# First attention of an eight-core layer stack: each head of a pair gets its own 64 rows of the TensorE array for the score matmuls

## The chip, the cores and the metric

One Trainium2 chip; the program runs on all 8 of its cores (two dies of four). Every core computes the first attention and the first feed-forward block in full; the later layers are split over the cores. The metric is the device time of the slowest core, in microseconds (us). TensorE (PE in the profile) multiplies a stationary operand, which a separate instruction loads (PEld, LDWEIGHTS), by a moving one, into PSUM. VectorE is DVE, ScalarE is ACT, GpSimd is POOL, and SP issues most of the transfers.

## The reference, cut to what matters

The input is 2048 tokens of 256 numbers. The first layer is causal attention with 16 heads of 16 numbers each:

```python
qkv = jnp.einsum('bsd,od->bso', x, w_project)          # x: layernormed, 2048 x 256
q, k, v = ...                                          # each 16 heads x 2048 x 16
att = jnp.einsum('bhqd,bhkd->bhqk', q, k) / math.sqrt(HEAD_DIM)
att = jnp.where(causal, -1e9, att)
att = jax.nn.softmax(att, axis=-1)
out = jnp.einsum('bhqk,bhkd->bhqd', att, v)            # then w_out, layernorm, residual
```

A quantised feed-forward block, a second attention (own rows of each core only) and a mixture of experts follow. The change touches none of them.

## The kernel before

`layers` runs the stages one behind the other, each in a block of its own, so that a stage starts when every engine has issued all of the stage before. `first_projections` makes queries and keys, each as a high part and a low part (so that two one-pass products come close to a full-precision one), and stores them to a DRAM tensor `split_qk`. `Operands.load` brings one pair of heads back from there into SBUF, into one of two slots. It is called for pairs 0 and 1 at the end of `first_projections`, by SP (L766 for the keys, L771 for the queries), and for the later pairs from `narrow_attention`.

The operands of a pair before: 96 rows (partitions), `ROWS = 3 * PART`, where `PART` is 32: the 16 numbers of the one head and the 16 of the other. The keys stand there as high, low, high, both heads together. The queries stand as high, high, low, once for each head, and in the copy for head h the 16 rows of the other head are zero. So one product over 96 rows is (high key x high query + low key x high query + high key x low query) for one head. Four more rows (96 to 99) are ones in `keys`, and in `queries` they hold the high and low part of the negated row maximum, two rows for each head: with them one product over 100 rows gives score minus maximum.

`narrow_attention` works on 32 units: unit k is pair p of heads (8 pairs) and query block qi (4 blocks of 512 queries). Its work is a list of steps that `NarrowSteps` writes out once; all engines walk the same list. The kinds of step:

- X (L1157): one head's scores of 128 queries against up to 512 keys, into a bank of M, only to find row maxima. 640 of these. VectorE takes the maximum (L1258). On the diagonal (c == qi, 256 of the 640) the matmul has 256, 256, 384 or 512 columns, and a bfloat16 matmul of 128 columns with the causal mask is added into the same bank (L1161).
- R (L1168): the maxima of a unit are turned into rows. ScalarE and VectorE split them, and SP sends them into the extra rows of `queries` (L1094). 32 of these.
- S (L1179): for 128 keys the scores against 512 queries, one matmul for each head, into two banks of S. ScalarE takes the exponential of both (L1232). 320 steps, 640 matmuls; on the diagonal 512, 384, 256 and 256 columns.
- PV (L1199): for two S steps and two heads, values times exponentials, in four groups of 32 columns of the array, in float32 (each matmul is two instructions in the trace). 160 of these. A first matmul with zeros (L1190) clears the bank at each unit's start.
- W (L1208): the sums of a unit are turned back and VectorE divides (L1281, L1283). 32 of these.

X, R and W share the three banks of M, the ring: `slot` makes TensorE wait for `s_free` until the item three places back was read by VectorE. S has two buffers of two banks, and O one bank, so that all 8 banks of PSUM are in use.

The order of the list: `NarrowSteps` goes through 160 double steps s (two S steps each). In each it puts S, some X, S, some X, the PV of two double steps earlier (`LAG`), then the rest of the new X. `goal` says how many X are placed: from the fourteenth to the twenty-sixth double step on, 4 in each, until all 640 are placed some 12 double steps before the end. `cut` and `rest` say how many go where: of 4, one behind the first S, two behind the second, one behind the PV. A W stands behind the PV and X of one step later. So the usual order is S X S X X PV X. The pattern repeats with each pair of heads (20 double steps, 80 X).

Of the kernel before, what the change touches and what calls it, by code (L numbers as in the profile page):

```python
# [6 lines left out]
F32 = mybir.dt.float32  # L7
F32R = mybir.dt.float32r
# [6 lines left out]
P = 128  # L15
T = 2048
# [3 lines left out]
TQ = 512  # L20
# [713 lines left out]
class Operands:  # L734
# [6 lines left out]

    HD = D // HEADS
    PART = 2 * HD
    ROWS = 3 * PART
    LOADED = 9 * 16

    STAGES = 4

    def __init__(self, nc, ctx, split):
        sb = lambda n, s, d: ctx.enter_context(nc.sbuf_tensor(n, s, d))  # L750
        self.split = split
        self.keys, self.queries = sb("keys", [P, 2, T], F32R), sb("queries", [P, 2, 2, T], F32R)
        self.wH, self.wL = (sb(n, [P, C, 4 * D], F32R) for n in ("projectH", "projectL"))
        self.s_store = [ctx.enter_context(nc.semaphore(f"store{i}")) for i in range(self.STAGES)]
        self.s_ops = [ctx.enter_context(nc.semaphore(f"ops{i}")) for i in range(2)]

    def clear(self, pool, signal):
        pool.memset(self.queries[:].rearrange("p r h t -> p (r h t)").bitcast(F32), 0.0).then_inc(signal, 1)
        pool.wait_ge(signal, 1)
        pool.memset(self.keys[:].rearrange("p r t -> p (r t)")[self.ROWS:P].bitcast(F32), 1.0).then_inc(signal, 1)  # L760

    def load(self, sp, p):
        slot, done = p % 2, self.s_ops[p % 2]
        mine = slice(p * self.PART, (p + 1) * self.PART)
        for r, part in enumerate((0, 1, 0)):
            sp.dma_start(self.keys[r * self.PART:(r + 1) * self.PART, slot, :].bitcast(F32),  # L766
                         self.split[part, 1, mine, :]).then_inc(done, 16)
        for r, part in enumerate((0, 0, 1)):
            for h in range(2):
                at, head = r * self.PART + h * self.HD, p * self.PART + h * self.HD  # L770
                sp.dma_start(self.queries[at:at + self.HD, slot, h, :].bitcast(F32),  # L771
                             self.split[part, 0, head:head + self.HD, :]).then_inc(done, 16)

    def stored(self, eng, e):

# [203 lines left out]
class NarrowSteps:  # L979
# [11 lines left out]
    def __init__(self):  # L991
        self.units = [(p, qi) for p in range(PAIRS) for qi in range(NQ)]
        double = [(k, jj) for k, (_, qi) in enumerate(self.units) for jj in range(2 * (qi + 1))]
        maxima, until = [], []
        for k, (_, qi) in enumerate(self.units):
            maxima += [("X", k, qi * BQ + i, c, h) for i in range(BQ) for c in range(qi + 1) for h in range(2)]
            until.append(len(maxima))
        first = [n for n, (k, jj) in enumerate(double) if jj == 0]

        steps, late = [], {}  # L1000
        done, turned, before = 0, 0, 0
        for s in range(len(double) + self.LAG + 2):
            near = [until[k] for k, at in enumerate(first) if at <= s + self.LEAD]
            goal = min(len(maxima), max(near[-1], min(4 * s + 50, done + 5)))
            new, settled, before, done = maxima[done:goal], before, done, goal
            cut, rest = (len(new) + 2) // 4, 3 * len(new) // 4
            if s < len(double):
                k, jj = double[s]

                while turned < len(self.units) and (until[turned] <= settled or turned == k):  # L1010
                    if until[turned] > before:
                        steps += new
                        new, cut, rest = [], 0, 0
                    steps.append(("R", turned))
                    turned += 1
                steps += [("S", k, 2 * jj)] + new[:cut] + [("S", k, 2 * jj + 1)] + new[cut:rest]
                new = new[rest:]
            if 0 <= s - self.LAG < len(double):
                k, jj = double[s - self.LAG]
                steps.append(("PV", k, jj))  # L1020
                if jj == 2 * self.units[k][1] + 1:
                    late[s + 1] = k
            steps += new
            if s in late:
                steps.append(("W", late.pop(s)))
        steps += [("W", k) for k in late.values()]
        self.steps, self.at, self.count = steps, {}, {}
        for s in steps:
            kinds = [s[0]] + ["ring"] * (s[0] in "XRW")
            kinds += ["diagonal"] * (s[0] == "S" and s[2] // BQ == self.units[s[1]][1])  # L1030
            for kind in kinds:
                self.at[kind, s] = self.count.get(kind, 0)
                self.count[kind] = self.at[kind, s] + 1
        self.last = {}
        for s in steps:
            if s[0] in ("X", "S", "PV"):
                self.last[s[0], s[1]] = s


def narrow_attention(nc, sh, ops, V):  # L1040
# [7 lines left out]
    HD, PART, ROWS = ops.HD, ops.PART, ops.ROWS  # L1048
    keys, queries = ops.keys, ops.queries
    RING = 3  # L1050
    VC = HD + 1
    with ExitStack() as ctx:
        sb = lambda n, s, d: ctx.enter_context(nc.sbuf_tensor("n_" + n, s, d))
# [11 lines left out]
        causalB = sb("causalB", [P, P], BF16)  # L1065
        M = ctx.enter_context(nc.psum_tensor("n_M", [P, RING, TQ], F32))
        S = ctx.enter_context(nc.psum_tensor("n_S", [P, 2, 2, TQ], F32))
# [3 lines left out]
        s_ring, s_free, s_high = sem("ring"), sem("free"), sem("high")  # L1071
# [13 lines left out]
        with nc.Block() as block:  # L1085
            @block.sync
            def _(sp):
                def max_rows(k):
                    p, qi = plan.units[k]
                    sp.wait_ge(s_free, plan.at["ring", ("R", k)] + 1)  # L1090
                    for h in range(2):
                        for x in range(2):
                            at = ROWS + 2 * h + x
                            sp.dma_start(queries[at:at + 1, p % 2, h, qi * TQ:(qi + 1) * TQ].bitcast(F32),  # L1094
                                         rows[h * BQ:(h + 1) * BQ, k % 2, x, :].bitcast(F32)).then_inc(s_row[k % 2], 16)


                for e in range(NQ * 4 - ops.STAGES, NQ * 4):
                    ops.stored(sp, e)
                for step in plan.steps:  # L1100
                    if step[0] == "R":
                        max_rows(step[1])
                    elif step[0] == "PV" and step[2] == 0 and step[1] % NQ == 1 and 2 <= step[1] // NQ + 1 < PAIRS:
                        p = step[1] // NQ + 1

                        scored(sp, NQ * (p - 1) - 1)
                        ops.load(sp, p)
# [31 lines left out]
            def _(pe):  # L1139
                def slot(step):  # L1140
                    e = plan.at["ring", step]
                    if e >= RING:
                        pe.wait_ge(s_free, e - RING + 1)
                    return M[:, e % RING, :]

                pe.wait_ge(s_masks, 1)
                for step in plan.steps:
                    kind = step[0]
                    if kind == "X":
                        _, k, i, c, h = step  # L1150
                        p, qi = plan.units[k]
                        out = slot(step)
                        ops.loaded(pe, p)
                        width = (i % BQ + 1) * P if c == qi else TQ

                        wide = max(width, 2 * P)
                        m = pe.matmul(out[:, 0:wide], queries[0:ROWS, p % 2, h, i * P:(i + 1) * P],  # L1157
                                  keys[0:ROWS, p % 2, c * TQ:c * TQ + wide], start=True, stop=(c < qi),
                                  skip_group_check=True)
                        if c == qi:  # L1160
                            m = pe.matmul(out[:, width - P:width], sh.identB[:], causalB[:], start=False, stop=True,  # L1161
                                      skip_group_check=True)
                        m.then_inc(s_ring, 1)
                    elif kind == "R":
                        k = step[1]
                        out = slot(step)
                        pe.wait_ge(s_neg, k + 1)
                        pe.transpose(out[0:2 * BQ, 0:P], negmax[:, k % 2, :], sh.ident[:]).then_inc(s_ring, 1)  # L1168
                    elif kind == "S":
                        _, k, j = step  # L1170
                        p, qi = plan.units[k]
                        n, at = plan.at["S", step], min(offset(k, j), TQ - 2 * P)
# [3 lines left out]
                        if n >= 2:  # L1176
                            pe.wait_ge(s_exp, n - 1)
                        for h in range(2):
                            m = pe.matmul(S[:, n % 2, h, at:TQ], keys[0:ROWS + 4, p % 2, j * P:(j + 1) * P],  # L1179
                                          queries[0:ROWS + 4, p % 2, h, qi * TQ + at:(qi + 1) * TQ], start=True, stop=True)  # L1180
                        m.then_inc(s_scores, 1)
                    elif kind == "PV":
                        _, k, jj = step
# [908 lines left out]
```

## Time and profile before

| | us |
|---|---|
| median of 3 timed runs | 1451.59 (1449.63 to 1460.06) |
| span of the profiled execution, slowest core (5) | 1449.0 |
| the other cores of that execution | 1442.8 to 1447.6 |
| `narrow_attention` in it, from its first X to its last score matmul | 83.9 to about 624 |
| a pair of heads in the steady pattern | 63.7 |

The profiled execution's span is 2.6 us under the median and 0.6 us under the lowest timed run. The profile names an engine, a line of the kernel, what is written and read, and how long it took. A matmul's duration runs from its start to a modelled end, so matmuls that follow each other overlap, and what one costs is read from the starts of successive ones.

### The profile page before, as it was taken

To read this page: it belongs to the slowest core of one execution; us is meant where nothing else is said; L and a number is where in the kernel's file an instruction comes from. 1 tells how busy PE (TensorE), PEld (TensorE's weight loads), DVE (VectorE), ACT (ScalarE), POOL (GpSimd) and SP (SyncE) were. 2 spreads that over 40 slices of the span, in tenths; PEclk is the share of its full clock that TensorE was granted. 3 is DMA by queue.
4 is the path that set the end of the run, shared out by engine and by line. 5 is a ranking of instruction groups with operands and counts; after the bars stand their busy time and mean duration, and the time that the engine had idled before them with its cause. 6 is when DMAs were issued, how large, how long until landed. Compare 5 with 4: busy or idle time off the path is not lost. (4 is left out here: it accounts for less than half of the span.)

```text
span 1449.0 us, 21975 instructions; the slowest of 8 cores (1442.8 to 1449.0 us)
## 1 busy us (share of the span) xinstructions
PE 1278.3 (88%) x7928; PEld 948.7 (65%) x7928; DVE 921.5 (64%) x1758; ACT 698.9 (48%) x1104; POOL 233.6 (16%) x249
## 2 busy tenths in 40 slices
PE   2858999999999999964999847999999999996786
PEld 2734555555555555453888746888888888886676
DVE  4347787777877777445555564665665665664586
ACT  3412655555565555745222363544544544544454
POOL 3010011101101010012000030210210210211574
PEclk9957999999999999995999968999999999998799
DMA  3750020201202020011100002101101101003840
GB/s 95 196 116 1 2 45 2 45 16 31 45 2 45 2 45 2 1 52 44 22 23 23 1 1 67 33 1 33 34 1 34 33 2 33 9 0 117 225 142 8
DMA packets 39926, 59.01 MB, mean 41 GB/s; under 512 B 9419, under 2 KB 32781, under 8 KB 37389
## 3 DMA queue, kind: packets, MB, share of 16 engines
q1 hardware_dynamic: 39821, 57.61, 16.0%
q8 instruction: 67, 1.10, 0.3%
q14 instruction: 38, 0.31, 0.1%
HBM read 48.61 MB, written 8.72 MB: 40 GB/s over the span
## 5 line engine op out<-in xcount | busy, mean ns | idle before, releaser
L1258 DVE TENSOR_REDUCE n_pieces<-n_M 128x1 f32<-128x512 f32 (+3 forms) x640 | 368.3, 607 | 107.9 <-PE n_M L1157 61.2
L1157 PE MATMUL n_M<-keys,queries 96*128 96x512 f32 (+2 forms) x640 | 247.2, 429 | 17.1 <-DVE n_causalB L1243 16.7
L1157 PEld LDWEIGHTS n_M<-keys,queries 96*128 96x128 f32 x640 | 125.7, 199 | 148.7 <-DVE n_pieces L1258 118.3
L1179 PE MATMUL n_S<-queries,keys 100*128 100x512 f32 (+2 forms) x640 | 198.2, 394 | 10.2 <-DMA queries<-n_rows 9.6
L1232 ACT ACTIVATE N<-n_S 128x1024 f32<-128x1024 f32 (+3 forms) x160 | 135.0, 894 | 103.5 <-PE n_S L1179 103.5
L1232 ACT ACTIVATE X<-n_S 128x1024 f32<-128x1024 f32 (+3 forms) x160 | 134.7, 893 | 77.9 <-PE n_S L1179 77.9
L1179 PEld LDWEIGHTS n_S<-queries,keys 100*128 100x128 f32 x640 | 110.2, 195 | 30.4 <-DMA queries<-n_rows 10.3
L1466 POOL TENSOR_TENSOR w_valuesL<-w_vt,w_valuesH 128x512 fp32r<-128x512 f32 x32 | 41.5, 1296 | 297.9 <-ACT w_valuesH L1616 297.9
L1199 PE MATMUL n_O<-X,Y 128*32 128x512 f32 (+3 forms) x640 | 78.8, 545 | 0.0
L1199 PE MATMUL n_O<-N,Y 128*32 128x512 f32 (+3 forms) x640 | 78.0, 540 | 0.0
L1484 PE MATMUL w_TR<-w_vH,xH 128*128 128x256 f32 x256 | 73.7, 288 | 4.7 <-DVE w_ptL L1710 4.7
L1133 POOL TENSOR_SCALAR_AFFINE_SELECT N<-N 128x256 f32<-128x256 f32 x64 | 25.2, 406 | 323.4 <-ACT N L1232 323.4
L1585 ACT ACTIVATE w_probs<-w_probs,w_negmax 128x1024 f32<-128x1024 f32 (+1 forms) x32 | 50.6, 1581 | 49.5 <-DVE w_probs L1703 49.5
L1672 DVE SCALAR_TENSOR_TENSOR w_keysL<-w_TR,w_bk,w_keysH 128x512 fp32r<-128x512 f32 x64 | 48.1, 751 | 41.0 <-ACT w_keysH L1601 40.8
L1827 POOL TENSOR_TENSOR e_wL<-e_wS,e_wH 128x768 fp32r<-128x768 f32 x33 | 63.1, 1925 | 62.8 <-ACT e_wH L1897 62.8
L1484 PE MATMUL w_TR<-w_vH,xL 128*128 128x256 f32 x256 | 72.4, 283 | 0.0
L1484 PE MATMUL w_TR<-w_vL,xH 128*128 128x256 f32 x256 | 72.4, 283 | 0.0
L1616 ACT CAST w_valuesH<-w_vt 128x512 fp32r<-128x512 f32 x64 | 38.6, 618 | 67.0 <-DVE w_vt L1689 67.0
L550 ACT ACTIVATE sg_f<-AB_f 128x512 f32<-128x512 f32 x32 | 19.2, 599 | 100.4 <-PE AB_f L498 100.4
L1601 ACT ACTIVATE w_keysH<-w_TR,w_bk 128x512 fp32r<-128x512 f32 x64 | 44.0, 688 | 41.0 <-PE w_TR L1484 41.0
L641 DVE TENSOR_TENSOR mid_f<-sg_f,AB_f 128x512 f32<-128x512 f32 x32 | 22.0, 687 | 64.6 <-ACT sg_f L550 64.4
L1161 PE MATMUL n_M<-n_causalB,identB 128*128 128x128 bf16 x256 | 61.5, 240 | 0.0
(251 smaller groups left out, 3168.7 us busy)
## 6 DMA issues: line engine op xcount, KB each, us to landing
split_qk<-f_stage SPq DMA_DIRECT2D x32, 256.0 KB, 5.1
e_wS<-in_expert_weights SPq DMA_DIRECT2D x4, 1920.0 KB, 22.3
keys<-split_qk SPq DMA_DIRECT2D x24, 256.0 KB, 4.5
queries<-split_qk SPq DMA_DIRECT2D x48, 128.0 KB, 6.7
X<-in_L_attn_x SPq DMA_DIRECT2D x8, 512.0 KB, 8.4
e_wS<-in_expert_weights SPq DMA_DIRECT2D x2, 1536.0 KB, 13.9
e_gate<-gates SPq DMA_DIRECT2D x4, 704.0 KB, 20.1
queries<-n_rows SPq DMA_DIRECT2D x128, 2.0 KB
```

Source lines behind the costliest of these rows:

```text
L1157: m = pe.matmul(out[:, 0:wide], queries[0:ROWS, p % 2, h, i * P:(i + 1) * P], keys[0:ROWS, p % 2, c * TQ:c * TQ + wide], start=True, stop= ...
L1161: m = pe.matmul(out[:, width - P:width], sh.identB[:], causalB[:], start=False, stop=True, skip_group_check=True)
L1179: m = pe.matmul(S[:, n % 2, h, at:TQ], keys[0:ROWS + 4, p % 2, j * P:(j + 1) * P], queries[0:ROWS + 4, p % 2, h, qi * TQ + at:(qi + 1) * T ...
L1199: m = pe.matmul(O[r:r + 32, at:TQ], vp[:, p % 2, j, h, :], probs[plan.at["S", ("S", k, j)] % len(probs)][:, h, at:TQ], start=False, stop=( ...
L1232: act.activation(probs[n % len(probs)][:, :, at:TQ], S[:, n % 2, :, at:TQ], ACT.Exp)\
L1258: dve.tensor_reduce(pieces[:, k % 2, h, i % BQ, c:c + 1], src[:, 0:width], AX.X, ALU.max)\
L1466: pool.tensor_tensor(vL[:, 2 * n:2 * n + 2, :], vt[:, n % VRING], vH[:, 2 * n:2 * n + 2, :], ALU.subtract).then_inc(s_vl[0], 1)
L1484: m = pe.matmul(out, x, y, start=(n == 0), stop=(n == len(passes) - 1))
L1585: act.activation(row(u, s), row(u, s), ACT.Exp, scale=-1.0, bias=negmax[:, u % 4, 2 * s:2 * s + 1], accum_out=sums[:, u % 4, s:s + 1]).the ...
L1601: act.activation(kH[:, u % 2, part * TQ:(part + 1) * TQ], src, ACT.Identity, bias=bias["k"][:, u:u + 1]).then_inc(s_high, 1)
L1672: dve.scalar_tensor_tensor(kL[:, u % 2, ts], src, bias["k"][:, u:u + 1], kH[:, u % 2, ts], ALU.add, ALU.subtract).then_inc(s_free, 1)
L1827: pool.tensor_tensor(wL[:, e % SLOTS, :], wS[:, e, :], wH[:, e % SLOTS, :], ALU.subtract)\
```

## The change

Each head of a pair has its own half of the array rows: head h's three parts of 16 rows stand in partitions 64h to 64h + 47, in `keys` and `queries` alike, and no zero rows are left. An X matmul goes over 48 rows, an S matmul over 50 (the last two: ones against that head's maxima). X is issued for both heads together: TensorE waits for the slots of both, issues both matmuls, then on the diagonal both mask matmuls. `LOADED` goes from 9 to 12 transfers for a pair, each of 128 KB (before three of 256 KB and six of 128 KB). In the list, X comes in even numbers: of 4, two behind the first S, none behind the second, two behind the PV. The start of the list may place 6 in a double step, before 5. So the usual order becomes S XX S PV XX.

```diff
     PART = 2 * HD
-    ROWS = 3 * PART
-    LOADED = 9 * 16
+    ROWS = 3 * HD
+    SIDE = P // 2
+    LOADED = 12 * 16
...
-        self.keys, self.queries = sb("keys", [P, 2, T], F32R), sb("queries", [P, 2, 2, T], F32R)
+        self.keys, self.queries = sb("keys", [P, 2, T], F32R), sb("queries", [P, 2, T], F32R)
...
     def clear(self, pool, signal):
-        pool.memset(self.queries[:].rearrange("p r h t -> p (r h t)").bitcast(F32), 0.0).then_inc(signal, 1)
-        pool.wait_ge(signal, 1)
-        pool.memset(self.keys[:].rearrange("p r t -> p (r t)")[self.ROWS:P].bitcast(F32), 1.0).then_inc(signal, 1)
+        for h in range(2):
+            late = slice(h * self.SIDE + P // 4, (h + 1) * self.SIDE)
+            pool.memset(self.keys[:].rearrange("p r t -> p (r t)")[late].bitcast(F32), 1.0).then_inc(signal, 1)
+
+    def side(self, t, h, extra=0):
+
+        return t[h * self.SIDE:h * self.SIDE + self.ROWS + extra]
 
     def load(self, sp, p):
         slot, done = p % 2, self.s_ops[p % 2]
...
+        for h in range(2):
+            mine = slice((2 * p + h) * self.HD, (2 * p + h + 1) * self.HD)
+            for r, part in enumerate((0, 1, 0)):
+                at = h * self.SIDE + r * self.HD
+                sp.dma_start(self.keys[at:at + self.HD, slot, :].bitcast(F32),
+                             self.split[part, 1, mine, :]).then_inc(done, 16)
+            for r, part in enumerate((0, 0, 1)):
+                at = h * self.SIDE + r * self.HD
+                sp.dma_start(self.queries[at:at + self.HD, slot, :].bitcast(F32),
+                             self.split[part, 0, mine, :]).then_inc(done, 16)
...
-            goal = min(len(maxima), max(near[-1], min(4 * s + 50, done + 5)))
+            goal = min(len(maxima), max(near[-1], min(4 * s + 50, done + 6)))
             new, settled, before, done = maxima[done:goal], before, done, goal
-            cut, rest = (len(new) + 2) // 4, 3 * len(new) // 4
+            cut, rest = (len(new) + 4) // 8 * 2, len(new) // 4 * 2
...
                         _, k, i, c, h = step
+                        if h:
+                            continue
                         p, qi = plan.units[k]
-                        out = slot(step)
+                        outs = [slot(("X", k, i, c, h)) for h in range(2)]
...
-                        m = pe.matmul(out[:, 0:wide], queries[0:ROWS, p % 2, h, i * P:(i + 1) * P],
-                                  keys[0:ROWS, p % 2, c * TQ:c * TQ + wide], start=True, stop=(c < qi),
-                                  skip_group_check=True)
-                        if c == qi:
-                            m = pe.matmul(out[:, width - P:width], sh.identB[:], causalB[:], start=False, stop=True,
+                        for h in range(2):
+                            m = pe.matmul(outs[h][:, 0:wide], ops.side(queries, h)[:, p % 2, i * P:(i + 1) * P],
+                                      ops.side(keys, h)[:, p % 2, c * TQ:c * TQ + wide], start=True, stop=(c < qi),
                                       skip_group_check=True)
-                        m.then_inc(s_ring, 1)
+                            if c < qi:
+                                m.then_inc(s_ring, 1)
+                        for h in range(2 if c == qi else 0):
+                            pe.matmul(outs[h][:, width - P:width], sh.identB[:], causalB[:], start=False, stop=True,
+                                      skip_group_check=True).then_inc(s_ring, 1)
...
                         for h in range(2):
-                            m = pe.matmul(S[:, n % 2, h, at:TQ], keys[0:ROWS + 4, p % 2, j * P:(j + 1) * P],
-                                          queries[0:ROWS + 4, p % 2, h, qi * TQ + at:(qi + 1) * TQ], start=True, stop=True)
+                            m = pe.matmul(S[:, n % 2, h, at:TQ], ops.side(keys, h, 2)[:, p % 2, j * P:(j + 1) * P],
+                                          ops.side(queries, h, 2)[:, p % 2, qi * TQ + at:(qi + 1) * TQ],
+                                          start=True, stop=True)
```

## Rows read from the trace of the kernel before

**Rows 1.** The page: busy tenths in 40 slices of 36.2 us, and the granted clock.

```profile
span 1449.0 us, 21975 instructions; the slowest of 8 cores (1442.8 to 1449.0 us)
...
PE   2858999999999999964999847999999999996786
...
PEclk9957999999999999995999968999999999998799
```

**Rows 2.** Windows: length, busy PE, PEld, DVE, ACT, POOL, PEclk, DMA share, GB/s.

```profile
194.00:257.70 63.70, 63.70 (x397) 34.98 (x397) 49.76 (x97) 36.81 (x49) 6.87 (x17) 1.00 0.15 26
...
84.00:129.60 45.60, 35.35 (x98) 20.75 (x98) 28.50 (x56) 6.55 (x9) 2.87 (x8) 0.50 0.20 43
129.60:626.00 496.40, 494.63 (x3042) 268.31 (x3038) 367.31 (x712) 289.49 (x376) 52.24 (x130) 1.00 0.11 21
```

**Rows 3.** Who waited for whom, 84 to 626 us: us in total, times, longest.

```profile
PEld n_M L1157 <- DVE n_pieces L1258: 118.3, 179, 0.8
...
DVE n_pieces L1258 <- PE n_M L1161: 38.7, 88, 1.3
```

**Rows 4.** All reduces of the stage, from the page: count, busy us, mean ns, idle.

```profile
L1258 DVE TENSOR_REDUCE n_pieces<-n_M 128x1 f32<-128x512 f32 (+3 forms) x640 | 368.3, 607 | 107.9 <-PE n_M L1157 61.2
```

**Rows 5.** Timeline, 400 to 403.3 us: start, duration, engine, line, tiles, count, [idle before].

```profile
400.12 4.38 DVE L1258 TENSOR_REDUCE n_pieces<-n_M 128x1 f32<-128x512 f32 x7 [0.55 <-PE n_M L1157]
...
400.39 0.63 PE L1157 MATMUL n_M<-keys,queries 96*128 96x512 f32 x2
...
400.86 0.63 PE L1179 MATMUL n_S<-queries,keys 100*128 100x512 f32 x2
...
401.57 0.19 PEld L1157 LDWEIGHTS n_M<-keys,queries 96*128 96x128 f32 x1 [0.28 <-DVE n_pieces L1258]
401.99 0.16 PEld L1199 LDWEIGHTS n_O<-X,Y 128*32 128x32 f32 x8 [0.24 <-issue]
...
402.56 0.19 PEld L1157 LDWEIGHTS n_M<-keys,queries 96*128 96x128 f32 x1 [0.41 <-DVE n_pieces L1258]
...
402.90 0.20 PEld L1157 LDWEIGHTS n_M<-keys,queries 96*128 96x128 f32 x1
...
403.26 0.10 PEld L1161 LDWEIGHTS n_M<-n_causalB,identB 128*128 128x128 bf16 x1 [0.15 <-issue]
...
403.30 0.71 PE L1179 MATMUL n_S<-queries,keys 100*128 100x512 f32 x2
```

**Rows 6.** Timeline, 391.9 to 396.8 us: a PV, and what follows one.

```profile
391.91 0.16 PEld L1199 LDWEIGHTS n_O<-N,Y 128*32 128x32 f32 x8 [0.23 <-ACT X L1232]
...
392.91 0.19 PEld L1157 LDWEIGHTS n_M<-keys,queries 96*128 96x128 f32 x1 [0.84 <-DVE n_pieces L1258]
...
393.02 1.09 PEld L1208 LDWEIGHTS n_M<-n_collapse,Y 128*128 128x128 f32 x8
...
393.45 0.69 DVE L1258 TENSOR_REDUCE n_pieces<-n_M 128x1 f32<-128x512 f32 x1 [0.92 <-PE n_M L1157]
...
396.40 0.19 PEld L1157 LDWEIGHTS n_M<-keys,queries 96*128 96x128 f32 x1 [0.84 <-DVE n_pieces L1258]
...
396.51 0.42 PEld L1179 LDWEIGHTS n_S<-queries,keys 100*128 100x128 f32 x2
396.74 0.63 PE L1179 MATMUL n_S<-queries,keys 100*128 100x512 f32 x2
```

**Rows 7.** A reduce that frees a bank (timeline, 401.1 to 401.4 us).

```profile
400.82 0.69 DVE L1258 TENSOR_REDUCE n_pieces<-n_M 128x1 f32<-128x512 f32 x1
```

**Rows 8.** Timeline, SP, 71 to 76 us: the load of pair 0.

```profile
71.60 1.26 SPq L766 DMA_DIRECT2D keys<-split_qk  x3
72.90 2.72 SPq L771 DMA_DIRECT2D queries<-split_qk  x6
```

**Rows 9.** Timeline at the stage's start, at the lower clock: successive diagonal X.

```profile
84.78 0.35 PEld L1157 LDWEIGHTS n_M<-keys,queries 96*128 96x128 f32 x1
...
85.24 0.35 PEld L1157 LDWEIGHTS n_M<-keys,queries 96*128 96x128 f32 x1
```

More of the change, by code:

```diff
@@ L757, in clear @@
     def clear(self, pool, signal):
-        pool.memset(self.queries[:].rearrange("p r h t -> p (r h t)").bitcast(F32), 0.0).then_inc(signal, 1)
-        pool.wait_ge(signal, 1)
-        pool.memset(self.keys[:].rearrange("p r t -> p (r t)")[self.ROWS:P].bitcast(F32), 1.0).then_inc(signal, 1)
+        for h in range(2):
[3 more added lines that the diff above has]
+        return t[h * self.SIDE:h * self.SIDE + self.ROWS + extra]
     def load(self, sp, p):
         slot, done = p % 2, self.s_ops[p % 2]
[L764 to L772, printed above, removed]
+        for h in range(2):
[8 more added lines that the diff above has]
+                             self.split[part, 0, mine, :]).then_inc(done, 16)
     def stored(self, eng, e):
@@ L1092, in max_rows @@
                         for x in range(2):
-                            at = ROWS + 2 * h + x
-                            sp.dma_start(queries[at:at + 1, p % 2, h, qi * TQ:(qi + 1) * TQ].bitcast(F32),
+                            at = h * ops.SIDE + ROWS + x
+                            sp.dma_start(queries[at:at + 1, p % 2, qi * TQ:(qi + 1) * TQ].bitcast(F32),
                                          rows[h * BQ:(h + 1) * BQ, k % 2, x, :].bitcast(F32)).then_inc(s_row[k % 2], 16)
```

## The prediction

> **What bounds the kernel now.** I read the page's slices first. TensorE is busy throughout slices 4 to 17, the first attention, at full clock [rows 1]. The windows make that exact: from 129.6 to 626 us it is busy 494.6 of 496.4 us, while VectorE is busy 367 and ScalarE 289 [rows 2]. The pattern repeats: a pair of heads takes 63.7 us, and five more windows of that length look like the one shown [rows 2]. So TensorE sets the pace, and its time for a pair is what the change can move. The waits come next: TensorE's loads wait 118 us for VectorE's maxima (a bank of the ring that isn't free), and VectorE waits for TensorE in turn [rows 3]. Most of the first is only late on paper, since a PV still runs beneath; but it says that the ring of three is near its limit. That is the place to look at, because VectorE's work stays: 640 reductions of 0.607 us on the mean [rows 4].
>
> **Prices before, from the timelines.** X and S of 512 columns follow each other 0.235 us apart (two in 0.47 us, from 400.39 to 400.86) [rows 5]. From an X's load to the next PV's load are 0.42 us (401.57 to 401.99), so leaving for the PV costs 0.19 over 0.235 [rows 5]. A PV is 1.00 us from its load to the next X's load, and 0.57 us where its columns are few (the last of a unit) [rows 5, 6]. Behind it the first X's load isn't hidden: X load to S load 0.11 us, to the S matmul 0.34 us [rows 6]. From an X's load to VectorE's start are 0.54 us (392.91 to 393.45) [rows 6]. A full reduction takes 0.69 us; seven in a row take 4.38 us, thus 0.615 apart [rows 5]. One that ends at 401.51 releases the X load at 401.57: 0.06 us [rows 5, 7]. A diagonal X of 512 columns with its mask takes 0.36 us, 0.12 more than without (402.90 to 403.26) [rows 5].
>
> **What the change takes from TensorE.** For a pair of heads, X and S are 160 matmuls with 71,680 columns (widths by the code, 56 of 512, 8 of 384 and 16 of 256 for each kind). If the two halves of the array run at once, half of the columns and half of the 0.02 us around each matmul go: 71,680 columns at 0.213 us for 512 are 29.9 us, half is 15.0, and 80 x 0.02 is 1.6. So 16.6 of 63.7 us are on offer. That halves work side by side rests on one row: eight PV instructions in four column groups of 512 columns are through in 1.00 us, where one after the other at 0.235 us they would take 1.9 at least [rows 6]. For row groups no row of the trace shows it, so I bound a pair of matmuls between 0.235 and 0.47 us and take 0.235.
>
> **What takes its place.** The new order is S XX S PV XX, and a pair of X waits until *both* its banks are free. With three banks, the second bank is that of the first X of the pair just before. Follow a full step from the load of the XX behind a PV, at 0. VectorE starts on its first maximum at 0.54 and frees it at 0.54 + 0.69 + 0.06 = 1.28. TensorE has issued the S long before, at 0.11 + 0.235 + 0.235 = 0.6, and stands idle for some 0.7 us; behind the waiting X stand S and PV, which nobody else may issue. At 1.28 the second XX loads (exposed again: 0.34 to the S matmul), then S and the way to the PV 0.42, then the PV 1.00. The step is 1.28 + 0.76 + 1.00 = 3.04 us. TensorE is idle for a quarter of it, and VectorE too waits some 0.5 us behind each PV. The saved matmul time turns into a wait for a bank.
>
> Diagonal pairs gain less still. The two masks go over all 128 rows and stand behind both X. I price the block: load 0.11, stream 0.15 (mean of 352 columns), leaving the halves 0.19 (as for the PV; bounds 0.10, what the mask's load waits now, and 0.25), two masks 0.13, back 0.08 (bounds 0 and 0.25), then S and the way to the PV 0.42: 1.08 us in place of 0.76.
>
> The Trainium skill has a rule that speaks against the change (TensorEngine Tiling (Array Packing), Key Properties): a change of tiling mode, other than of the tile, drains the array. The 0.19 us from X to PV agree. By that rule every mask, R and W would now pay it both ways, which would put the way back at about 0.19 in place of 0.08 and the result some 10 us higher; with no drain at the masks the result would be some 22 us lower, as rival 1 has it.
>
> **The sum over the 20 steps of a pair** (D: diagonal; lower case: others; the XX behind the PV first):
> - xx S xx S, 3 of these, 3.04 each: 9.1
> - the same with a W between, 3 of these: here two ring items stand ahead, so the second X's bank must be freed, 0.6 later: 3.64 each: 10.9. The W (8 loads in 1.09 us [rows 6]) fits in the wait
> - xx S DD S, 7 of these: 1.28 + 1.08 + 1.00 = 3.36 each: 23.5
> - the same with an R, 2 of these: 3.96 each, since the R takes a bank: 7.9
> - xx DD S S: 3.60; DD W R S DD S: 4.43; DD S DD S 3.28; DD R S xx S 3.41; DD S xx S 2.96 (reductions of a diagonal X: 0.49 us on the mean, as the 607 ns of all 640 need with 0.69 for the full ones [rows 4]): 17.7
>
> Together 69.1. The short PVs take off 4 x 0.43, narrow S 0.6: 66.8. The same kind of sum made for the kernel before (48 X at 0.235, 32 diagonal ones at 0.25, S 16.5, PVs 18.3, ways 6.0, W, R and zeros 4.9) gives 65.0 where 63.7 were measured, so I take 1.3 off: 65.5, which is 1.8 us more for a pair than before. From 129.6 to where the X end at 596 us are 466 us, 7.3 pairs: +13 us.
>
> **Around it.** SP issues 24 transfers for pairs 0 and 1 in place of 18, 0.45 us each (six in 2.72) [rows 8], and the stage's block waits for SP: +2.7 us. The bytes stay the same; later loads have slack of several steps, as no load is late now. At the start the clock is at 0.50 [rows 2] and a diagonal X takes 0.46 us [rows 9]; two cost 0.9 now, while a pair that waits for a bank, loads, streams, drains and masks takes some 1.3. Eight such blocks, less 0.4 each for four plain pairs, and small gaps for the rest: +3 us. At the end twelve steps have no X: ScalarE's two exponentials, 2.0 us, are as long as TensorE's work there, so only about 1 us is gained. The memsets that go or shrink lie in the stage before, long before the loads. Sum: 13 + 2.7 + 3 - 1 = +18 us. From the profiled 1449.0 that is 1467; the median of the runs stands 2.6 above, so 1469.
>
> **Rivals.**
> 1. *Mode changes are free and loads are hidden* (faster). Then the diagonal's 0.19 goes from 16 blocks and the 0.11 behind each PV from 20 steps: 65.5 - 3.0 - 2.2 = 60.3, 3.4 under before; x 7.3 is -25, +5 around it: 1432. For it: the PV's eight loads start within 0.16 us [rows 6]. Against it: each change to and from the PV costs now. If PV's own drain went too, 1405. Chance 0.26.
> 2. *About equal.* Half of these costs appear: 62.5 to 64.5 for a pair, 1445 to 1460. Chance 0.18.
> 3. *The halves don't run at once* (slower; the change doesn't do what it says). The first S hides in the wait for the bank (0.11 + 0.47 + 0.47 is 1.05, under 1.28), the second XX and S don't: 0.47 in a plain step, some 0.4 on the mean. 20 x 0.4 = 8 us a pair, x 7.3 is +58: 1527. It decides from 0.3 us for a matmul pair. Chance 0.08.
> 4. *The clock falls* (slower). TensorE would stream for about half of a step, before three quarters. From 84 to 129.6 us it worked 35 of 45.6 us and had 0.50 (1.2 GHz) all the time [rows 2]. A step at that level costs some 1.6 us more; if a quarter of 160 steps fell there, +64: 1533. Against it: with PVs in the mix it is at 1.00 (2.4 GHz) without a gap. Chance 0.05.
> 5. *The whole 16.6 us for a pair arrive*, down to VectorE's 49.8 us [rows 2]: 14 x 7.3 = 100 less, 1350. It needs a fourth bank, and there is none. Chance 0.03.
>
> **How the numbers follow.** My forecast, the wait for the bank with paid mode changes, has 0.40. It lies between 1455 and 1490 by the bounds of the diagonal's terms; a fifth of it falls within 1%. One per cent, 14.5 us, is about what a measurement of this kernel can tell from no change. Faster: rivals 1 (nine tenths of it) and 5, 0.27. Slower: 0.32 of mine, rivals 3 and 4, and a little, 0.46. Within: the rest, 0.27. The range goes from 1428, leaving out rival 5 and the far part of 1, to 1528.
>
> **What would show it.** Right: the pairs of X and S start within 0.02 us of each other; a pair of heads takes 64 to 67 us; in a step TensorE stands idle some 0.5 to 0.7 us behind the first S, waiting for the maxima; VectorE's busy share in the stage stays at about 0.75; the stage starts 2.7 us later. Wrong: a period under 62 us, second matmuls that start 0.2 us late, or a clock under 1.00 after 130 us.

## The result and the profile after

The changed kernel takes 1634.88 us (median of 5 runs, 1623.44 to 1674.73) against 1451.01. The ratio is 1.1245, with a 95% interval from 1.1197 to 1.1293: 12% slower. I had forecast 1469 with a range to 1528, so the sign was right and the size was not. Some executions of an eight-core program run with one die's cores at a lower clock than the other's; the ratios leave these out, the medians don't.

The page of the kernel after, to set beside [rows 1] (there are again 40 slices, now of 40.5 us):

```profile
span 1621.7 us, 21681 instructions; the slowest of 8 cores (1599.4 to 1621.7 us)
...
PE   3647989898989889998938998589999999999686
...
PEclk9855695959575785766878999799999999999799
```

TensorE is still nearly always busy. What is new stands in the last line: after the fourth slice the granted clock was 9 all through the attention, and now it goes up and down between 5 and 9. The windows (columns as in [rows 2]) give it exactly:

```profile
247.00:284.00 37.00, 35.11 (x142) 12.25 (x142) 15.45 (x34) 14.04 (x17) 1.63 (x4) 0.50 0.01 2
285.00:308.00 23.00, 19.24 (x133) 7.46 (x133) 18.54 (x35) 13.62 (x18) 3.25 (x8) 1.00 0.00 1
...
137.00:788.00 651.00, 588.81 (x2954) 224.78 (x2956) 360.59 (x711) 293.06 (x367) 52.08 (x126) 0.69 0.11 16
309.30:391.30 82.00, 73.69 (x393) 27.94 (x392) 48.50 (x96) 38.46 (x49) 7.06 (x17) 0.75 0.15 20
```

From the first PV to near the end of the stage the clock is 0.69 on the mean, where [rows 2] had 1.00. It has two levels: 37 us at 0.50 (1.2 GHz), then 23 us at 1.00 (2.4 GHz). A pair of heads takes 82.0 us in this stretch, against 63.7. VectorE's reductions take 606 ns on the mean, as before (607 [rows 4]); in the 37 us at the lower level it is busy for 15 and waits for TensorE, in the 23 us at the higher one for 18.5. So TensorE has slowed down, and VectorE has not:

```profile
L1269 DVE TENSOR_REDUCE n_pieces<-n_M 128x1 f32<-128x512 f32 (+3 forms) x640 | 361.2, 606 | 281.6 <-PE n_M L1166 186.2
```

All of the loss is in this stage: it begins at 86.6 us in place of 83.9, and its last W loads at 801.2 in place of 624.2, 177 us later, while the span grew by 172.7.

SP has the eight groups of three loads that the change asks for, before the last stores:

```profile
71.46 1.25 SPq L773 DMA_DIRECT2D keys<-split_qk  x3
72.76 1.34 SPq L777 DMA_DIRECT2D queries<-split_qk  x3
...
82.43 1.83 SPq L818 DMA_DIRECT2D split_qk<-f_stage  x4
```

The 24 loads take 0.46 us each, 11.0 us together; the 18 before took 8.2 (71.60 to 79.81). The stores behind them start 2.6 us later, and the first X 2.7, as foretold.

Now one step at the full clock, in the timeline, to set beside [rows 5] and [rows 6]:

```profile
321.63 0.19 PEld L1166 LDWEIGHTS n_M<-keys,queries 48*128 48x128 f32 x2 [0.84 <-DVE n_pieces L1269]
...
321.97 0.40 PE L1189 MATMUL n_S<-queries,keys 50*128 50x512 f32 x2
322.16 2.45 DVE L1269 TENSOR_REDUCE n_pieces<-n_M 128x1 f32<-128x512 f32 x4 [0.28 <-PE n_M L1166]
...
322.93 0.21 PEld L1166 LDWEIGHTS n_M<-keys,queries 48*128 48x128 f32 x2 [1.00 <-DVE n_pieces L1269]
...
323.97 0.16 PEld L1210 LDWEIGHTS n_O<-X,Y 128*32 128x32 f32 x8 [0.24 <-issue]
...
324.96 0.19 PEld L1166 LDWEIGHTS n_M<-keys,queries 48*128 48x128 f32 x2 [0.83 <-DVE n_pieces L1269]
```

Two S matmuls of 512 columns last 0.40 us together. In the kernel before two lasted 0.63 us [rows 5], thus one some 0.40 (0.63 less the 0.235 between starts). So the halves do run at once. VectorE starts 0.53 us behind the load (I had 0.54), the second X loads at 1.30 (1.28), the diagonal block and S take 1.04 (1.08), the PV 0.99 (1.00). The step is 3.33 us, and I had 3.36. A step with two diagonal X pairs (PV, DD S DD S; 3.32 us at full clock in this trace) falls on the lower level at 258.18 us:

```profile
258.18 0.29 PEld L1166 LDWEIGHTS n_M<-keys,queries 48*128 48x128 f32 x2 [1.66 <-issue]
...
261.45 0.20 PEld L1210 LDWEIGHTS n_O<-X,Y 128*32 128x32 f32 x8 [0.33 <-issue]
...
263.32 0.29 PEld L1166 LDWEIGHTS n_M<-keys,queries 48*128 48x128 f32 x2 [1.66 <-issue]
```

It takes 5.14 us, its PV 1.87. All 20 kinds of step occur at both levels on one core or another of this execution. At the lower one each takes 1.4 to 2.6 us more, 1.8 on the mean: 103.3 us for a pair of heads in place of 67.0.

Those 67.0 us come together like this. Of the 20 kinds of step 16 occur at full clock on the slowest core. They add up to 53.2 us; my walk, with its 1.3 not yet taken off, gives 53.2 for these. The other four occur at full clock on core 4 (from 401.71 us) and core 7 (439.79 to 450.07 us): 3.58, 3.34, 3.30 and 3.65 us, 13.9 together where the walk has 13.6. So a pair is 3.3 us over before at the same clock, +24 us in 7.3 pairs. With 2.7 for the loads and 6.5 that the stage's start lost besides (the first PV comes at 137.5 us in place of 128.3), some 33 us of the 173 are the order's and the loads'. The other 140, an estimate by difference, are the clock's: the experiments had to say what takes it.

### The profile page after: what moved, and what is told of

It reads as the page before. It is cut to its first block and busy times, and to the rows that moved or that the text cites. A ratio compares the mean times of both kernels' runs of the same rounds, so it can differ in the third digit from the quotient of the medians.

```text
span 1621.7 us, 21681 instructions; the slowest of 8 cores (1599.4 to 1621.7 us)
## 1 busy us (share of the span) xinstructions
PE 1373.7 (85%) x7928; PEld 899.6 (55%) x7928; DVE 914.4 (56%) x1758; ACT 710.7 (44%) x1104; POOL 231.6 (14%) x249
## 5 line engine op out<-in xcount | busy, mean ns | idle before, releaser
L1269 DVE TENSOR_REDUCE n_pieces<-n_M 128x1 f32<-128x512 f32 (+3 forms) x640 | 361.2, 606 | 281.6 <-PE n_M L1166 186.2
L1166 PE MATMUL n_M<-keys,queries 48*128 48x512 f32 (+2 forms) x640 | 193.0, 592 | 95.7 <-DVE n_pieces L1269 73.2
L1166 PEld LDWEIGHTS n_M<-keys,queries 48*128 48x128 f32 x640 | 82.5, 239 | 326.3 <-DVE n_pieces L1269 217.9
L1243 ACT ACTIVATE X<-n_S 128x1024 f32<-128x1024 f32 (+3 forms) x160 | 141.1, 897 | 138.3 <-PE n_S L1189 137.3
L1189 PE MATMUL n_S<-queries,keys 50*128 50x512 f32 (+2 forms) x640 | 172.8, 540 | 12.7 <-DMA queries<-n_rows 10.4
L1210 PE MATMUL n_O<-X,Y 128*32 128x512 f32 (+3 forms) x640 | 110.5, 742 | 0.0
L1210 PE MATMUL n_O<-N,Y 128*32 128x512 f32 (+3 forms) x640 | 107.6, 725 | 0.0
L1189 PEld LDWEIGHTS n_S<-queries,keys 50*128 50x128 f32 x640 | 78.3, 242 | 48.1 <-issue 15.0
L1550 PE MATMUL w_TR<-ident,w_probs 128*128 128x128 f32 x384 | 57.8, 273 | 1.0 <-DVE w_ptL L1721 0.5
L1495 PE MATMUL w_TR<-xH,w_kH 128*128 128x512 f32 x128 | 52.7, 412 | 6.8 <-POOL w_kL L1468 6.8
```

The lines of the kernel that those rows point to most:

```text
L1166: m = pe.matmul(outs[h][:, 0:wide], ops.side(queries, h)[:, p % 2, i * P:(i + 1) * P], ops.side(keys, h)[:, p % 2, c * TQ:c * TQ + wide], ...
L1189: m = pe.matmul(S[:, n % 2, h, at:TQ], ops.side(keys, h, 2)[:, p % 2, j * P:(j + 1) * P], ops.side(queries, h, 2)[:, p % 2, qi * TQ + at:( ...
L1210: m = pe.matmul(O[r:r + 32, at:TQ], vp[:, p % 2, j, h, :], probs[plan.at["S", ("S", k, j)] % len(probs)][:, h, at:TQ], start=False, stop=( ...
L1243: act.activation(probs[n % len(probs)][:, :, at:TQ], S[:, n % 2, :, at:TQ], ACT.Exp)\
L1269: dve.tensor_reduce(pieces[:, k % 2, h, i % BQ, c:c + 1], src[:, 0:width], AX.X, ALU.max)\
L1495: m = pe.matmul(out, x, y, start=(n == 0), stop=(n == len(passes) - 1))
```

## The experiments

Two theories. *Clock*: the granted clock falls because the array works less, and everything else is as the walk has it. *Order*: the new order and its waits cost the time themselves. Below the first, two readings: it is the time in which the array streams that counts, or how many of its rows work in it.

**1. Fillers in both halves** (`e1_fill_both`), in the place where TensorE waits for the bank:

```diff
+                        if behind[0:1] == ("S",) if behind else False:
+                            ahead = plan.at["S", behind] + 1
+                            pe.wait_ge(s_exp, ahead - 1)
+                            ops.loaded(pe, p)
+                            for _ in range(3):
+                                for side in range(2):
+                                    pe.matmul(S[:, ahead % 2, side, :], ops.side(queries, side)[:, p % 2, i * P:(i + 1) * P],
+                                              ops.side(keys, side)[:, p % 2, 0:TQ], start=True, stop=True, ...)
                         outs = [slot(("X", k, i, c, h)) for h in range(2)]
```

> The changed kernel with filler work: where an X pair stands behind an S, TensorE first waits for the exponential that frees the next S buffer (done by then) and streams three pairs of 512-column matmuls, one in each half of the array, into that buffer, which the next S overwrites. They lie in the 0.7 us in which TensorE stands idle for a bank. Theory clock: TensorE's clock falls because it streams for too small a part of the time; at full clock a pair of heads takes 66.7 us (the changed kernel's own full-clock steps), plus some 2 us in the steps whose idle is shorter. Then the granted clock is 1.00 from 140 us on and the time is 1480 to 1510 us. Rival order: the time went into the waits of the new order themselves, at any clock; then the fillers can only add: 1635 to 1700.

Measured: 1525.3 us (1514 to 1623), ratio 1.0415 [1.0314, 1.0515]. Useless work *added* to the changed kernel makes it over 100 us faster. Windows:

```profile
367.20:436.40 69.20, 67.96 (x508) 33.44 (x507) 48.44 (x96) 38.62 (x49) 7.09 (x17) 1.00 0.17 25
140.00:640.00 500.00, 489.48 (x3517) 239.42 (x3517) 339.43 (x672) 268.37 (x333) 48.68 (x117) 0.96 0.15 21
```

A pair of heads takes 69.2 us at 1.00 (67.0 and 2.2 us for fillers that find less idle time; I had 68.7). By theory order it could only have got longer. The time is somewhat above my 1480 to 1510: the clock rises only at 164 us and is at the lower level again for 17 us, from 243.

**2. Fillers in one half** (`e5_fill_one`): `range(1)` in place of `range(2)` in the inner loop.

> As the run with fillers in both halves, but the three fillers stream in the lower half alone: as long a streaming time, half as many rows at work. If what keeps the clock up is the time in which the array streams at all, it is at 1.00 here too and the time is within 5 us of the other filler run (1480 to 1510). If it is how much of the array works, the clock falls in part of the steps, and the time lies between that run and 1635.

Measured: 1607.5 us, ratio 1.0897 [1.0771, 1.1023]; at full clock the same 69.2 us a pair. The fillers stream just as long as those of experiment 1 and work on half as many rows, and the clock is up for less of the time: 0.74 from 140 to 640 us, where experiment 1 has 0.96. So it isn't streaming time alone.

**3. Fillers of zeros in both halves** (`e8_fill_zeros`): operands from a bfloat16 tile of zeros, 48 rows in each half.

> The run with fillers in both halves, with zeros (bfloat16) as both operands of the fillers in place of keys and queries, 48 rows in each half as there. If the clock follows what is streamed and not the values, it is as there: 1505 to 1530 us, 1.00 in the steady part. If zeros don't count, the clock falls as in the changed kernel: 1600 or more.

Measured: 1526.3 us, ratio 1.0469 [1.0388, 1.0549], 0.94 from 140 to 640 us. As with real data (the intervals overlap): here the values make no difference. It suggests that the zero-padded rows of the kernel before counted as work too; experiment 9 tests that for rows of ones against zeros.

**4. The new order without the halves** (`e3_new_order_96rows`): the kernel before with

```diff
-            goal = min(len(maxima), max(near[-1], min(4 * s + 50, done + 5)))
+            goal = min(len(maxima), max(near[-1], min(4 * s + 50, done + 6)))
-            cut, rest = (len(new) + 2) // 4, 3 * len(new) // 4
+            cut, rest = (len(new) + 4) // 8 * 2, len(new) // 4 * 2
...
+                        outs = [slot(("X", k, i, c, h)) for h in range(2)]
```

> The kernel before (zero-padded 96 rows, nine loads) with only the new list and the issue of X in pairs that wait for two banks. Its matmuls can't overlap. By the walk over a step the first S hides in the wait, the second XX and S don't: 3.5 us for a plain step, 74 to 75 us for a pair of heads. Theory clock: TensorE streams for 0.73 of the time, so the clock stays at 1.00 and the time is 1515 to 1545. Rival order: the order itself costs most of the 184 us: 1600 or more.

Measured: 1524.3 us, ratio 1.0462 [1.0368, 1.0555]. A window of one pair:

```profile
221.60:292.90 71.30, 66.47 (x389) 34.19 (x392) 48.44 (x96) 38.74 (x49) 7.06 (x17) 1.00 0.13 23
```

The clock is at 1.00 in it. The time is near what I gave to the case in which halves don't overlap (1527), but in part by luck: a pair takes 71.3 us and I had 73.5 to 75. The order costs 4.6% with serial matmuls, 7.6 us a pair. With halves at full clock the overlap gives back 4.3 of these 7.6 us a pair.

**5. The halves without the new order** (`e2_old_order`): the changed layout with the old list, each X waiting for its own bank.

> The changed kernel's layout (48 and 50 rows in halves), with the old list and each X waiting for its own bank alone. No wait for two banks; TensorE issues S S as a side-by-side pair and single X. By the walk a plain step is 2.6 us, a diagonal one up to 3.0, streaming for about 0.8 of it if X are not beside each other. Theory clock with streaming time as its cause: clock 1.00 in most of the stage, 1385 to 1430. If fewer rows at work are what lets the clock fall: clock well under 1.00 and 1500 or more.

Measured: 1716 us (1669 to 1770), the slowest so far; it has no ratio. In the profiled execution, the shortest, every one of its cores took 1610 us or more at 0.79 to 0.83, where the kernel before has 1443 to 1449. Windows:

```profile
623.90:687.50 63.60, 62.98 (x393) 27.80 (x392) 49.00 (x97) 36.82 (x49) 6.87 (x17) 1.00 0.19 26
340.00:540.00 200.00, 199.70 (x768) 79.50 (x764) 98.59 (x189) 75.00 (x95) 13.81 (x34) 0.54 0.14 19
```

Where it is at 1.00, a pair takes 63.6 us, exactly as before the change; my 2.6 to 3.0 us a step were too low, since masks cost more here (experiment 8). From 340 to 540 us it is at 0.54 on the mean, and TensorE is busy for 199.7 of these 200 us. So idle time isn't needed for the clock to fall, and my first reading, streaming time, fails here too.

**6. Rows alone** (`e4_fewer_rows`): the kernel before with

```diff
-                        m = pe.matmul(out[:, 0:wide], queries[0:ROWS, p % 2, h, i * P:(i + 1) * P],
+                        m = pe.matmul(out[:, 0:wide], queries[0:48, p % 2, h, i * P:(i + 1) * P],
...
-                            m = pe.matmul(S[:, n % 2, h, at:TQ], keys[0:ROWS + 4, p % 2, j * P:(j + 1) * P],
+                            m = pe.matmul(S[:, n % 2, h, at:TQ], keys[0:50, p % 2, j * P:(j + 1) * P],
```

and the same rows of the other operands. It leaves out the second half of each product and the maxima.

> The kernel before, unchanged in its list, its issue one at a time and its loads; only the X matmuls contract over the first 48 rows in place of 96 and the S matmuls over the first 50 in place of 100. So the second half of each product is left out (low parts and maxima), and nothing overlaps. TensorE streams as many columns for as long as before; a pair of heads can only be longer by the way to and from the masks, up to 6 us. Theory streaming time: the clock stays at 1.00 in the stage and the time is 1450 to 1500. Theory rows at work: half as many rows let the clock fall as in the changed kernel, well under 0.9 in the stage, and the time is 1560 or more.

Measured: 1936.6 us, ratio 1.3289 [1.3198, 1.338].

```profile
340.00:540.00 200.00, 200.00 (x624) 95.73 (x616) 82.13 (x151) 60.69 (x76) 12.48 (x30) 0.50 0.09 17
```

Nothing of the schedule changed and nothing was added, the array streams as many columns, and on the slowest core the clock is at 0.50 for the whole stage; a pair takes 127 us. So matmuls over 48 and 50 rows are enough to take the clock, without the new order and without anything side by side. How much of this works in the changed kernel, where two halves run at once, experiments 1 and 9 show.

**7. How many rows** (`e11_66_rows`, `e13_64_rows`): the same edit with 66 and with 64 rows for both X and S.

> The kernel before with X and S over the first 66 rows in place of 96 and 100 (the rest of each product is left out). It needs more than half of the array, so no mode changes around the masks and the loads, list and pace are those before. If what took the clock in the run over 48 and 50 rows was the number of rows, a third fewer rows let it fall here too: under 0.9 in the stage, 1520 or more. If it was the half array as a mode, or groups of 32 rows, the clock stays at 1.00 and the time within 10 us of the kernel before.

> The kernel before with X and S over the first 64 rows (the rest of each product is left out): two rows fewer than the run over 66, but now a half of the array, with a mode change around every mask, R, W and PV. If the number of rows sets the clock, it is nearly as there: 1.00 or close to it in the steady part, a pair of heads at 64 to 69 us for the mode changes, 1460 to 1540. If half-array use as such takes the clock, it is at 0.50 throughout as over 48 and 50 rows: 1900 or more.

Measured: 66 rows 1474.1 us (1460 to 1555), ratio 1.0083 [1.0045, 1.0122]; 64 rows 1932.8 us, ratio 1.3191 [1.3105, 1.3277]. First the window over 66 rows, then that over 64:

```profile
271.40:335.10 63.70, 63.70 (x393) 34.89 (x392) 49.80 (x97) 36.84 (x49) 6.90 (x17) 1.00 0.14 27
```

```profile
340.00:540.00 200.00, 200.00 (x624) 95.64 (x616) 82.26 (x152) 60.68 (x75) 12.50 (x30) 0.50 0.09 17
```

Two rows fewer cost 460 us. Over 66 rows the pace is to the tenth that of the kernel before. On five of the eight cores the rise to 1.00 comes at 128 to 132 us, as before; on the other three, the slowest among them, at 165 to 198. Over 64 rows every core is at the lower level through the stage, but for 3 to 10 us on some. A plain count of rows could make that step only if its limit lay just between the two. More likely what counts there comes with half of the array: the half itself, or two groups of 32 rows in place of three, or the changes between half and whole array around each mask, R, W and PV, which 66 rows don't need. These runs don't tell the three apart.

**8. Without the masks** (`e6_no_mask` on the changed kernel, `e7_old_order_no_mask` on experiment 5, `e9_before_no_mask` on the kernel before): the maxima of a diagonal block are taken over later keys too. It leaves out the mask matmuls; softmax allows any bound.

> The changed kernel without the mask matmuls: the row maxima of diagonal blocks are then taken over the keys beyond the diagonal too. It leaves out 256 small matmuls and both mode changes around each of 128 blocks, which I priced at 0.32 us a block. At full clock a pair of heads then takes 66.8 - 16 x 0.32 = 61.7 us. The wait for the bank stays: plain steps 2.98 us. Clock: it fell in the changed kernel in the stretches rich in diagonal X. If these are the cause, it now stays up and the time is 1420 to 1460; if half an array at 0.55 of the time is too little anywhere, 1540 or more.

> The halves with the old list and each X waiting for its own bank alone, and without the masks. At full clock this shows what the mode changes around the masks cost there: with them a pair of heads took 63.6 us where the clock was 1.00 in that run; without them 57 to 59 (VectorE's reductions then set the pace at some 2.6 to 2.75 us a step). If it is 62 or more, the masks aren't what ate the gain. Clock as there: it may fall, then 1450 to 1650; if it holds, 1400 to 1420.

> The kernel before with the mask matmuls left out (the maxima of diagonal blocks taken over the keys beyond the diagonal as well, a bound that softmax allows). 32 of these at 0.12 us in a pair of heads: 63.7 becomes 59.5 to 60.5, with the clock at 1.00 as before. Time 1415 to 1430. It is the fair base for the halves without masks.

Measured, in this order: 1507.3 us, ratio 1.0315 [1.0255, 1.0376], clock 0.83, between the two times that I had set against each other; 1457.5 us (1431 to 1545), ratio 0.9920 [0.9858, 0.9981], clock 0.80; 1432.8 us, ratio 0.9825 [0.9784, 0.9867], clock 1.00 in the steady part. At full clock a pair takes 61.5 us in the changed kernel (I had 61.7), 57.6 with the halves in the old order, and 60.4 with the kernel before (window: 259.6 to 320.0 us). So the masks cost 6.0 us a pair among the halves (63.6 - 57.6) and 3.3 in the kernel before. The difference, 2.7, is what a mask costs more beside the halves. It eats most of what the overlap gives without masks, 2.8 (60.4 - 57.6). That it is the changes between halves and whole array is my reading; no run had a mask within the halves.

**9. More rows in the halves** (`e10_s_64_rows` on the changed kernel, `e14_old_order_64` on experiment 5, `e12_old_order_no_mask_64` on experiment 8's second):

```diff
+            pool.memset(self.queries[:].rearrange("p r t -> p (r t)")[late].bitcast(F32), 0.0)
...
-                            m = pe.matmul(S[:, n % 2, h, at:TQ], ops.side(keys, h, 2)[:, p % 2, j * P:(j + 1) * P],
-                                          ops.side(queries, h, 2)[:, p % 2, qi * TQ + at:(qi + 1) * TQ],
+                            m = pe.matmul(S[:, n % 2, h, at:TQ], ops.side(keys, h, 16)[:, p % 2, j * P:(j + 1) * P],
+                                          ops.side(queries, h, 16)[:, p % 2, qi * TQ + at:(qi + 1) * TQ],
```

> The changed kernel with one edit: the S matmuls contract over all 64 rows of a half in place of 50; the rows 50 to 63 hold ones in the keys and zeros in the queries, so that the result is the same and the streaming time too. If the clock follows the number of rows that a matmul uses, 28% more rows in S hold it up longer: the granted clock in the stage goes from 0.69 to 0.75 or more and the time from 1635 to 1610 or less. If it follows groups of 32 rows or the half that is addressed, nothing changes: within 15 us of 1635.

> Halves, old list, with the masks, S over 64 rows: the run of the halves in the old order that took 1669 and more over 50 rows, with the extra rows. At full clock 63.6 us for a pair of heads, as in that run's full-clock stretch: 1450 if the clock holds. If the rows count, as the runs without masks have it, the clock is up in most of the stage: 1450 to 1560. If the masks with their mode changes dominate, it stays at 1620 or more.

> Halves, old list, no masks, and the S matmuls over 64 rows in place of 50. At full clock 58 us for a pair of heads as without the extra rows, which would be 1408. If rows count for the clock, it is nearer to that: 1405 to 1435, and less spread. If they don't, 1430 to 1460 as the run over 50 rows.

| S over | 50 rows | 64 rows |
|---|---|---|
| changed kernel | 1.1245 [1.1197, 1.1293] | 1.0958 [1.0901, 1.1014] |
| old order, masks | 1716 us, no ratio | 1527.9 us, 1.0419 [1.0347, 1.0491] |
| old order, no masks | 0.9920 [0.9858, 0.9981] | 0.9712 [0.9683, 0.9742] |

All three got faster by rows that multiply ones by zeros; the product, the columns, the order and the changes of mode are the same. (The first one's median is 1634.0 us, close to that of the changed kernel; its ratio is the comparison, and its clock from 140 to 720 us is 0.74, just short of my 0.75.) Inside a half the number of rows does count. The last one holds the clock, at 1.00 from 197 us on:

```profile
257.40:315.00 57.60, 55.83 (x363) 25.37 (x362) 47.48 (x97) 36.59 (x49) 6.90 (x17) 1.00 0.22 29
```

With 1413.95 us (1411 to 1417) it beats the kernel before, the changed kernel, and the kernel before without masks; against the last of these by 1.1%, and their intervals don't touch.

## Why the prediction was wrong

- *The matmuls overlap; 16.6 us a pair are on offer.* Right as to overlap. The halves give back 4.3 us of 71.3 in the new order, 2.8 of 60.4 in the old one without masks.
- *The wait for two banks takes the gain.* Right as to the wait: 3.33 us measured for a step of 3.36, and VectorE frees the bank at 1.30 for 1.28. That 53.2 met 53.2 is in part luck, as errors of single kinds cancel: DD R S xx S took 2.83 us where I had 3.41, and the four steps behind a short PV took 14.0 where the walk, less 0.43 for each, has 12.6. Taking 1.3 off made it worse: the full-clock pair is 67.0, not 65.5. Experiment 4 shows that the order alone costs 4.6% with serial matmuls.
- *The masks' mode changes.* I priced the diagonal block at 1.08 us, 1.04 were measured. So the block's size was right in the new order; its parts weren't measured. What I had not priced is the mask beside overlapping halves in the old order: it costs 2.7 us a pair more there than in the kernel before (experiment 8).
- *The load adds 2.7 us, the start 3.* The first is exact. The start lost 6.5 more, not 3.
- *The clock stays at 1.00.* Here it failed. The sum has no term for the clock; I had its fall as a rival with a chance of 0.05 and a quarter of the steps, at 1.6 us each, and for streaming time as the reason. The clock was 0.69 on the mean, so some 0.6 of the time was at the lower level, each step there cost 1.8 us on the mean, and the rival's term of +64 should have been about +140. With the clock at 1.00 the other terms as measured would have given some 1451 + 33 = 1484 us, an estimate inside my range. What misled me was the argument against it, "with PVs in the mix it is at 1.00". That row [rows 2] was for matmuls over 96 and 100 rows; I carried it over to matmuls over half of the array, and looked at streaming time alone. Experiments 5 and 6 show that with TensorE busy all the time the clock still falls, and experiment 9 that more rows in the same matmuls bring part of it back. The row that I read for the rival held the hint: in the 45 us before the first PV, X matmuls over 96 rows kept TensorE busy for three quarters of the time and did not lift the clock.

What stays open is the rule by which rows count: 66 against 64 rows is a cliff, 50 against 64 rows in both halves a slope. The share that the changes between half and whole array have in the clock is open too: leaving out the masks raised it (experiment 8) and took time from TensorE at once. Nor was a mask tried that stays within the halves.

## What to carry to other kernels

Before you pack small matmuls into parts of the array, ask what holds the clock: the padding that you remove may be what kept TensorE at 2.4 GHz. Its price here was up to a factor of two: 127 us for 63.7 with single matmuls, 103.3 for 67.0 in the changed kernel. Zero rows cost no time in a matmul (57.6 us a pair over 50 and over 64 rows), so contract over the full half, or over more than half, where the operands allow it. Look too at what forces a change between parts and the whole array, here the masks. And walk one step through the ring before you pair its items: a pair that waits for two of three banks gives the overlap away.

## What the runs showed that I had not expected

- Matmuls over 66 rows, one at a time: 1.00 in the steady part and 63.7 us a pair. Over 64: 0.50 for 1038 us on end on the slowest core, 127 us a pair, with TensorE busy in both.
- Three pairs of filler matmuls in a step, of zeros even, made the changed kernel 7% faster (1635 to 1526 us).
- 14 more rows of ones times zeros in S took the halves without masks from 0.992 to 0.971 of the kernel before.
